# Layer 0's first product as three fp32r products of upper and lower parts, split an item ahead

**Trace summary.** How to read it: one execution, slowest core, us unless ns; L and a number is a source line. 1 busy time by engine, 2 the same in 40 slices (tenths; PEclk the granted TensorE clock), 3 DMA queues, 4 the chain that set the end, 5 groups by cost and what they waited for, 6 DMA issues and landing times. The chain is left out here.

```text
span 1351.9 us, 22457 instructions
## 1 busy us (share of the span) xinstructions
PE 1176.7 (87%) x6584; PEld 858.2 (63%) x6585; DVE 768.8 (57%) x1490; ACT 706.3 (52%) x1385; POOL 472.5 (35%) x515
## 2 busy tenths in 40 slices
PE   4999995464977679999998999999999579999995
PEld 3533331121444447877886777777777479999995
DVE  3715457786988986434332234343342679777773
ACT  2444443763976654543353434455344378777763
POOL 2200000783337666000001133222343247766764
PEclk9999998777988889999998999999999889999998
DMA  6000000100001223223204001101133984555543
GB/s 211 1 0 0 0 0 1 62 0 0 0 4 59 63 62 125 63 70 102 76 0 86 1 33 48 37 13 45 47 104 109 270 282 80 88 92 83 89 68 40
DMA packets 79345, 85.07 MB, mean 63 GB/s; under 512 B 15404, under 2 KB 72228, under 8 KB 79140
## 3 DMA queue, kind: packets, MB, share of 16 engines
q1 hardware_dynamic: 56610, 52.08, 14.0%
q0 software_dynamic: 16608, 27.08, 9.8%
q10 hardware_dynamic: 6050, 4.99, 1.2%
HBM read 52.79 MB, written 31.33 MB: 62 GB/s over the span
## 5 line engine op out<-in xcount | busy, mean ns | idle before, releaser
L1933 POOL DMA_INDIRECT out<-eo,zw x78 | 137.6, 1764 | 51.9 <-DVE eo L2083 39.2
L74 PE MATMUL ex_h<-zxH,w1c 128*128 128x256 f32 x624 | 122.8, 290 | 3.4 <-DVE w1c L2051 1.9
L1511 PE MATMUL l_e<-w2F,h3a 128*64 128x256 f32 x1024 | 115.8, 381 | 0.5 <-issue 0.5
L74 PE MATMUL ex_o<-ewHL,exH 128*128 x624 | 114.0, 283 | 0.0
L74 PEld LDWEIGHTS ex_h<-zxH,w1c 128*128 128x128 f32 x624 | 100.7, 193 | 5.2 <-DVE w1c L2051 3.3
L1834 POOL COPY w2F<-we 128x512 f32 x64 | 38.4, 616 | 179.5 <-PE l_e L1511 167.5
L74 PEld LDWEIGHTS ex_o<-ewHL,exH 128*128 128x128 f32 x624 | 97.3, 192 | 0.0
L1115 ACT ACTIVATE h2H__4216<-l_h,biases 128x512 fp32r<-128x512 f32 x64 | 44.2, 690 | 100.2 <-PE l_h L74 95.2
L1005 PE MATMUL l_h<-gH,w_out 128*128 128x512 f32 x128 | 62.1, 485 | 39.0 <-POOL gL L967 34.2
L1511 PEld LDWEIGHTS l_e<-w2F,h3a 128*64 128x64 f32 x1024 | 71.8, 137 | 37.8 <-issue 2.4
L422 PE MATMUL l_h<-Y,cnw 128*128 128x512 f32 x192 | 89.4, 609 | 2.6 <-PEq L196 2.6
(11 more groups left out here) (324 smaller groups left out, 3230.9 us busy)
## 6 DMA issues: line engine op xcount, KB each, us to landing
cw<-in_c_w SPq DMA_DIRECT2D x64, 256.0 KB, 3.0
zr<-z_rows SPq DMA_DIRECT2D x78, 129.0 KB, 2.7
z_rows<-pad SPq DMA_DIRECT2D x32, 258.0 KB, 5.9
ew<-in_ew POOLq DMA_DIRECT2D x12, 512.0 KB, 10.5
X<-in_xT SPq DMA_DIRECT2D x8, 512.0 KB, 9.1
out<-xt ACTq DMA_DIRECT2D x8, 512.0 KB
cw<-in_c_wT SPq DMA_DIRECT2D x8, 256.0 KB, 7.1
raw_w<-in_f_w SPq DMA_DIRECT2D x2, 1024.0 KB, 6.9
```

The source lines that it names most:

```text
L74: last = nc.tensor.matmul(out, weights[a], data[b], start=start and n == 0, stop=stop and n == len(PARTS) - 1)
L1511: last = nc.tensor.matmul(ps_e[ts(b % 2, SEQ), q % 2, 0:D], m.h3a[:, k, ts(b, SEQ)], w2[q % 2][:, k, columns(b)], start=k == 0, stop=k == ...
L1933: pool.indirect_dma_start(out, bass.IndirectOffsetOnAxis(ap=m.zw[:, p % KEPT, half, 1:2].bitcast(I32), axis=0), m.eo[:, t % RING], None, c ...
```

**Starting point.**

- median of 3 runs: 1359.88 us (1358.04 to 1361.69)
- the profiled execution: its own time, and the span of its trace: 1353.7 us, 1351.9 us
- busy over the span: TensorE, its weight loads, VectorE, ScalarE, GpSimd: 1176.7, 858.2, 768.8, 706.3, 472.5 us
- layer 0's cycles: from 63.7 us to about 235 us
- window 150 to 180 us: busy TensorE, VectorE, ScalarE, GpSimd: 30.00, 12.96, 14.74, 0.00 us
- granted TensorE clock in that window, as a share of full speed: 1.00
- cn_w1's first product in the window 70 to 250 us: TensorE busy: 83.5 us in 183 records

**Computes.**

```python
def _L0_ffn_ref(x, cn_w1, cn_b1, ..., gc_w3, gc_b3, adaptive_range):
    def _coupling_net(h, w1, b1, w2, b2, w3, b3, w4, b4):
        h = _gelu(h @ w1 + b1)          # 256 -> 256: the product that is changed
        h = _gelu(h @ w2 + b2)          # 256 -> 128
        h = _gelu(h @ w3 + b3)          # 128 -> 64
        return jax.nn.sigmoid(h @ w4 + b4)
    ...
    gf = _global_net(x.mean(axis=1, keepdims=True), ...)
    out = x
    for _ in range(3):
        tf = _coupling_net(out, cn_w1, cn_b1, ...)
        combined = 0.7 * gf + 0.3 * tf
        coupling = 0.1 + adaptive_range * (combined - 0.5) * 2.0
        out = out + coupling * _twist(out)
    return out
```

**Change tried.** The 256 x 256 matrix cnw1 is split once, by GpSimd in the block before the cycles, into an upper part (the value rounded to fp32r) and a lower part (the difference, in fp32r). For each chunk of each item ScalarE copies Y to an fp32r upper part yH, and VectorE subtracts it from Y into yL. Both parts have two buffers, by the item's parity, and are made while the item before runs, save for item 0 (and item 1's, made in item 0 too). TensorE's first product is then upper x upper, upper x lower and lower x upper, three fp32r matmuls where there was one fp32 matmul, and it waits for yL in place of the update of Y. The helper `products` and `PARTS` exist already and are used by other layers:

```diff
--- before.py
+++ after.py
@@ -163,6 +163,9 @@
                              ("gcw1", P, KD * 128), ("gcw2", P, 64), ("gcw3", 64, P)):
         place(nc, m, name, [rows, cols], F32, w)
         w += cols * 4
+    for name in ("cnw1H", "cnw1L"):
+        place(nc, m, name, [P, KD, 256], F32R, w)
+        w += KD * 256 * 4
     m.l0_work = w
     place(nc, m, "yt", [P, 2, PAIRS, D], F32, m.l0_work)
     place(nc, m, "cwr", [P, BPC, KD, D], F32, m.l0_work + 16 * KB)
@@ -273,6 +276,12 @@
             for c in range(NC):
                 for slot in COPIED["pool"]:
                     own_matrix(pool, pool.tensor_copy, c, slot)
+            pool.wait_ge(sem.cn_loaded, 16 * 5)
+            first = m.cnw1.rearrange("p (k n) -> p k n", k=KD)
+            pool.tensor_copy(m.cnw1H[:], first).then_inc(sem.cn_high, 1)
+            pool.wait_ge(sem.cn_high, 1)
+            pool.tensor_tensor(m.cnw1L[:], first, m.cnw1H[:].bitcast(F32), ALU.subtract).then_inc(sem.cn_low, 1)
+            pool.wait_ge(sem.cn_low, 1)
 
         @block.scalar
         def _(act):
@@ -398,7 +407,10 @@
             size *= x
         a += size
     assert a <= m.l0_work + 40 * KB
-    cnw1 = m.cnw1.rearrange("p (k n) -> p k n", k=KD)
+
+    place(nc, m, "yH", [P, 2, 2, KD, CH], F32R, m.l0_work + 41 * KB)
+    place(nc, m, "yL", [P, 2, 2, KD, CH], F32R, m.l0_work + 57 * KB)
+    cnw1 = (m.cnw1H, m.cnw1L)
     cnw2 = m.cnw2.rearrange("p (k n) -> p k n", k=KD)
     gcw1 = m.gcw1.rearrange("p (k n) -> p k n", k=KD)
 
@@ -412,14 +424,13 @@
         @block.tensor
         def _(pe):
             def first(j, x):
-                c = chunk(j, x)
-                if j >= NPAIR:
-                    pe.wait_ge(sem.y_upd, 4 * (j - NPAIR) + 2 * x + 2)
+                pe.wait_ge(sem.yl_done, 2 * j + x + 1)
                 for h in range(KD):
                     if j >= 1:
                         pe.wait_ge(sem.h1_act, 4 * (j - 1) + 2 * x + h + 1)
                     for k in range(KD):
-                        last = nc.tensor.matmul(ps_h1[:, x, h], cnw1[:, k, ts(h, P)], m.Y[:, k, ts(c, CH)], start=k == 0, stop=k == KD - 1)
+                        last = products(nc, ps_h1[:, x, h], [w[:, k, ts(h, P)] for w in cnw1],
+                                        [y[:, j % 2, x, k] for y in (m.yH, m.yL)], k == 0, k == KD - 1)
                     last.then_inc(sem.h1_mm, 1)
 
             def second(j, x):
@@ -477,6 +488,14 @@
 
         @block.scalar
         def _(act):
+            def high(j, x):
+
+                if j >= NPAIR:
+                    act.wait_ge(sem.y_upd, 4 * (j - NPAIR) + 2 * x + 2)
+                if j >= 2:
+                    act.wait_ge(sem.h1_mm, 4 * (j - 2) + 2 * x + 2)
+                nc.scalar.copy(m.yH[:, j % 2, x], m.Y[:, :, ts(chunk(j, x), CH)]).then_inc(sem.yh_act, 1)
+
             def first(j, x):
                 for h in range(KD):
                     act.wait_ge(sem.h1_mm, 4 * j + 2 * x + h + 1)
@@ -503,6 +522,8 @@
                         act.wait_ge(sem.cs_done, 2 * (i - 1) + x + 1)
                     nc.scalar.activation(m.th[:, x], ps_th[:, x], ACT.Tanh, bias=sc(m, m.CNB4), scale=0.5).then_inc(sem.th_act, 1)
 
+            high(0, 0)
+            high(0, 1)
             for j in range(NITEMS + 1):
                 if j < NITEMS:
                     first(j, 0)
@@ -513,6 +534,8 @@
                     third(j - 1)
                 if j < NITEMS:
                     first(j, 1)
+                if j + 1 < NITEMS:
+                    high(j + 1, 0)
                 if j == 0:
                     act.wait_ge(sem.g_mm, 2)
                     nc.scalar.activation(m.g2[0:64, :], ps_th[0:64, 0, ts(1, BATCH)], ACT.Gelu, bias=bias(m, "gc_b2", rows=64)).then_inc(sem.g_act, 1)
@@ -520,6 +543,8 @@
                     second(j, 0)
                 if j >= 1:
                     fourth(j - 1)
+                if j + 1 < NITEMS:
+                    high(j + 1, 1)
                 if j < NITEMS:
                     second(j, 1)
                 if j == 0:
@@ -528,11 +553,22 @@
 
         @block.vector
         def _(dve):
+            def low(j, x):
+
+                if j < NITEMS:
+                    dve.wait_ge(sem.yh_act, 2 * j + x + 1)
+                    nc.vector.tensor_tensor(m.yL[:, j % 2, x], m.Y[:, :, ts(chunk(j, x), CH)], m.yH[:, j % 2, x].bitcast(F32),
+                                            ALU.subtract).then_inc(sem.yl_done, 1)
+            low(0, 0)
+            low(0, 1)
+            low(1, 0)
+            low(1, 1)
             dve.wait_ge(sem.g_act, 3)
             nc.vector.tensor_scalar(m.coupl_b[:], m.tg[:], sc(m, m.GMUL), sc(m, m.TENTH), ALU.mult, ALU.add).then_inc(sem.coupl_b, 1)
             dve.wait_ge(sem.coupl_b, 1)
             for i in range(NITEMS):
                 last = i >= NITEMS - NPAIR
+                low(i + 2, 0)
                 for x in range(2):
                     c = chunk(i, x)
                     dve.wait_ge(sem.th_act, 2 * i + x + 1)
@@ -542,6 +578,7 @@
                         for h in range(KD):
                             xc = m.X[:, h, ts(c, CH)]
                             nc.vector.tensor_tensor(xc, xc, m.Y[:, h, ts(c, CH)], ALU.add).then_inc(sem.x1_part, 1)
+                low(i + 2, 1)
                 for x in range(2):
                     c = chunk(i, x)
                     dve.wait_ge(sem.cs_done, 2 * i + x + 1)
@@ -2101,7 +2138,7 @@
             steps(dve, body)
 
 
-L0_SEMS = """prepared ids_loaded cw_loaded cn_loaded cwr_pool cwr_dve cwr_act prep_pool prep_load prep_pe prep_hot prep_dve tok_mm tok_act y_added turn_mm
+L0_SEMS = """cn_high cn_low yh_act yl_done prepared ids_loaded cw_loaded cn_loaded cwr_pool cwr_dve cwr_act prep_pool prep_load prep_pe prep_hot prep_dve tok_mm tok_act y_added turn_mm
 h1_act h1_mm g_act sums g_mm h2_act h2_mm h3_act h3_mm th_act th_mm coupl_b cs_done t_done y_upd x1_part x1_sum""".split()
 L1_SEMS = """raw_loaded du_c_pool w1_loaded l1_const lap du_a lap_mm win_q win_t win_m win_mm du_u us_edge du_d du_c w1_scale wout_m
 wout_q w1_dve w1_rec us_mid du_b du_done du_max q_done hid_act hid_mm q_int q_high q_dve hid_max g_round g_mm1
```

**Forecast.** TensorE was taken to bound layer 0's cycles. A gain of 16.8 us less losses of 2.5 (start), 2.4 (items 8 and 9) and 0.5 (ScalarE's copy) gave 11.4 us, so 1348.5 us, range 1343.5 to 1354.

**Effect.** Change in run time: -0.95%.

| | before | after |
|---|---|---|
| median of 5 runs, us | 1359.95 (1358.04 to 1361.96) | 1346.61 (1344.39 to 1349.86) |
| ratio after / before, 95% interval | | 0.9905 [0.989, 0.9921] |
| the profiled execution: its own time, and the span of its trace, us | 1353.7, 1351.9 | 1346.61, 1344.9 |
| block of the cycles, from its first instruction to VectorE's first of layer 1, us | 63.70 to 235.55: 171.85 | 64.39 to 223.06: 158.67 |

The kernel is 13.3 us faster, 0.95%; the interval of the ratio is 10.7 to 15.0 us. The profiled execution of before was a quick one, 6 us under the median of its runs, so the two spans are only 7.0 us apart. The stage that was changed is compared inside the traces instead: its block is 171.85 - 158.67 = 13.18 us shorter. The rest of the trace is 6.2 us longer after; two traces of different executions do not tell whether that is more than chance.

What follows compares the result with a forecast made beforehand.

Steps and rivals of the forecast that it cites:

- TensorE bounds the stage, before and after: Layer 0's cycles: TensorE is busy throughout, at full clock, and the other engines wait for it.
- 0.70 us for a chunk, 16.8 us in all: First product of each of 24 chunks: twelve fp32r matmuls take 2.72 us against 3.42 by bare spacings.
- 2.5 us lost at the start: Start of the cycles: nothing lies ahead of the first copy and subtraction, so TensorE starts 2.5 us later.
- 2.4 us lost in items 8 and 9: VectorE's four additions to X precede the second chunk's lower part, which comes about 0.8 and 1.6 us late.
- 0.5 us for ScalarE's copy ahead of the second Gelu: Copy between two Gelus: the second would end near 2.75 of 2.87 us; 0.5 us counted for all items.
- The split of the matrix is hidden: Block before the cycles: GpSimd's split of the matrix ends before VectorE's last sums.
- The strongest way to a slower kernel: Copies and subtractions outlast their estimates, stopping TensorE 1.5 us in every item; with the start, about 1363 us.

**Why the prediction of 1348.5 us held, and which of its terms was wrong.**

The kernel took 1346.61 us, 13.3 us less than the 1359.95 us before; forecast were 1348.5 us and 11.4 us less. The main cause is what TensorE streams in a chunk's first product: eight records of fp32, 0.43 us apart, took 3.53 us, and twelve fp32r matmuls, 0.23 us apart, take 2.86 us. With every copy, subtraction and wait of the change kept but the product fp32 again, the kernel took 1358.01 us against 1356.14 us before on the same chip (ratio 1.0019 [1.0009, 1.0029]): the whole gain hangs on that product.

The Trainium skill, page "FP8 and Floating Point Precision", section "TensorE Precision Notes", says that true fp32 is four passes through the array, high and low part of either operand with each other. The trace agrees with that count: an fp32 matmul of 512 columns takes 2 x 0.43 = 0.86 us, 3.8 times the 0.227 us of an fp32r one. What each pass multiplies it does not show. By the page, the new code makes three of these four products itself and leaves out low times low.

Point by point:

- **TensorE bounds the stage, before and after: right.** It was busy 30.00 of 30 us in the middle of the stage before. After, the plain items come 11.42 us apart in place of 12.76, which is what two chunks' products of 2.86 in place of 3.53 us make (1.34 us). With one of the three products left out, they came 9.59 us apart, so TensorE still set the pace.
- **0.70 us for a chunk, 16.8 us in all: nearly.** It is 0.67 us for a chunk, so 12 x 1.34 = 16.1 us. The bare spacings fell short on both sides: eight fp32 records were put at 3.42 us where the product took 3.53, and twelve fp32r matmuls at 2.72 us where it took 2.86. Most of the 0.14 us stands at its start, where the first two matmuls are 0.34 us apart.
- **2.5 us lost at the start: right.** Nothing lies ahead of the first copy and the first subtraction, and TensorE began 2.45 us behind the block's start, where it had begun 0.04 us behind it: 2.41 us. With that one split made in the block before, TensorE began 0.17 us behind the block's start and the cycles took 156.05 us in place of 158.67: 2.3 us of it can be had back. The other 0.4 us of that difference are a shorter stretch at TensorE's lower clock, which the kernel without the later items' copies and subtractions had as well, with its first split where it was. The durations were estimated at 1.1 and 1.25 us from those for 512 columns, and were 1.04 and 1.22 us. The Trainium skill, page "VectorE: DVE Perf Modes", section on the TRN2 errata, gives (N + 151) / 0.96 ns for an fp32 tensor-tensor addition on VectorE; the estimate by it for 1,024 columns is 1224 ns, and the trace's mean over the 24 subtractions is 1224 ns.
- **2.4 us lost in items 8 and 9, where VectorE adds to X and the lower part comes 0.8 and 1.6 us late: wrong in size; this is the step that failed.** The lower part held TensorE up by 0.15 us in each, 0.3 us in all. That these are the items where TensorE waits for it was right; that VectorE's work would not fit into them was not. The prediction gives no working for the 0.8 us. The lengths of its records give it: two of 0.75 us, twelve of 0.68 us and two subtractions of 1.25 us are 12.2 us, 0.8 us more than an item. But the operations start closer together, those on 512 columns 0.60 us apart where a record is 0.68 us long, and VectorE's work on such an item took 10.8 us (10.83 us from coupling to coupling where one of the three products was left out, and it had no break). And if the second item is 1.6 us late because it takes over the lateness of the first, TensorE loses 1.6 us in all, not 0.8 + 1.6. In the kernel after:

```profile
181.46 1.26 ACT L523 ACTIVATE th<-l_th,scal 128x512 f32<-128x512 f32 x2 [0.38 <-PE l_th L461]
182.18 0.75 DVE L575 SCALAR_TENSOR_TENSOR cs<-th,scal,coupl_b 128x512 f32<-128x512 f32 x1 [0.63 <-ACT th L523]
182.84 1.29 DVE L580 TENSOR_TENSOR X<-X,Y 128x512 f32<-128x512 f32 x2
184.05 0.75 DVE L575 SCALAR_TENSOR_TENSOR cs<-th,scal,coupl_b 128x512 f32<-128x512 f32 x1
184.71 1.29 DVE L580 TENSOR_TENSOR X<-X,Y 128x512 f32<-128x512 f32 x2
185.92 1.22 DVE L560 TENSOR_TENSOR yL<-Y,yH 128x1024 fp32r<-128x1024 f32 x1
187.05 0.68 DVE L585 TENSOR_TENSOR t<-cs,Y 128x512 f32<-128x512 f32 x1
187.19 0.50 PE L74 MATMUL l_h<-yH,cnw1H 128*128 128x512 f32 x1
...
191.85 1.13 PE L461 MATMUL l_th<-h3F,cnw 64*128 64x512 f32 x4
...
193.74 0.75 DVE L575 SCALAR_TENSOR_TENSOR cs<-th,scal,coupl_b 128x512 f32<-128x512 f32 x1 [0.63 <-ACT th L523]
```

  Two additions on X take 1.21 us from start to start (182.84 to 184.05), not 1.37. The lower part is done at about 187.14 us, and TensorE, which came free at 187.03, starts at 187.19. VectorE was not full: it waited 0.63 us for the tanh at 182.18 and again at 193.74. What held TensorE up was a path through three engines: from a fourth product (180.28) over the tanh, the coupling and the additions to the lower part and TensorE's next start (187.19) it is 6.91 us, and from there to the next fourth product (191.85) 4.66 us. That makes 11.57 us, 0.15 us more than a plain item.
- **0.5 us for ScalarE's copy ahead of the second Gelu: nothing was lost.** The Gelu behind the copy was expected to end 2.75 us into the 2.87 us that TensorE spends on other work; it ended 2.61 us into them (181.08, from 178.47), so the margin is 0.26 us. In this item the copy runs from 179.26 to 180.29, TensorE's product is done at about 180.3, and the Gelu starts at 180.39, 1.92 us behind that product's start; before it was 1.92 us as well (86.45 and 88.37, in item 1):

```profile
178.67 0.69 ACT L504 ACTIVATE h1F<-l_h,biases 128x512 f32<-128x512 f32 x1 [0.68 <-PE l_h L74]
179.26 1.03 ACT L497 CAST yH<-Y 128x1024 fp32r<-128x1024 f32 x1
...
180.39 0.69 ACT L510 ACTIVATE h2F<-l_h,biases 128x512 f32<-128x512 f32 x1
```

  With the copies and subtractions of all items but the first two left out, the plain items still came 11.42 us apart, so they cost TensorE nothing there.
- **The split of the matrix is hidden: right.** GpSimd's subtraction ran from 57.04 to 58.36 us, and the work of its block ended with VectorE's sums at 63.9 us.
- **The strongest way to a slower kernel, 1.5 us of waits in every item, did not come about**, since the copy and the subtraction took no longer than estimated.

Why the forecast came so near is in part luck. By the measured terms it would have been 16.1 - 2.4 - 0.3 = 13.4 us instead of 11.4: the losses were set 2.7 us too high, and the gain, 0.7 us too high as well, made up for some of that.

The sum as measured in the block: 2.41 us lost at the start; 1.77 us gained up to the first third product, where part of the work runs at 1.2 GHz; 13.28 us gained over ten items; 0.54 us in the drain. That makes 13.18 us, of the 13.3 us by which the medians differ. The tail behind the last third product is the same 15.83 us in either kernel (219.72 to 235.55, 207.23 to 223.06), for VectorE's updates of X set it (after, it works without a break from 205.3 to 222.5 us).

**What to carry to other kernels.**

Where TensorE is the bound and computes in fp32, three fp32r products of upper and lower parts are a fifth shorter than one fp32 product (2.86 against 3.53 us here), and the splits cost nothing here in the items where they were made an item ahead on engines with room. Look where the pipeline has nothing ahead of it: the first split cost 2.4 us of time at the start, and could be made in the block before. Add up an engine's operations by the distance of their starts, not by the lengths of their records, when the question is whether it will be late, and follow the path of the data through the other engines too: here an engine with 0.6 us of idle time in an item still came 0.15 us late.

**What the runs showed of the hardware that was not expected.**

- Records of VectorE on 512 fp32 columns are 0.68 us long but start 0.60 us apart, so each overlaps the next by about 0.08 us; over the 14 operations on 512 columns of a late item that is 1.1 us.
- TensorE's stretch at 1.2 GHz, from its first matmul of the cycles on, was 3.4 us before, where TensorE had been idle for 2.6 us, 4.2 us after and 4.6 us with the product fp32 again, both behind 5.05 us of idle time, and 3.4 us with the first split early (2.8 us idle). But with the copies and subtractions of all items but the first two left out it was also 3.4 us, behind 5.05 us of idle time, so the idle time alone does not set it. The windows show that the clock had fallen at different moments of the idle time: about 2.6 us ahead of the first matmul after, 3.4 us ahead of it with the later copies left out, and only about as it began before and with the split early. What sets that moment is open; it is worth 0.4 to 0.6 us here. The Trainium skill, page "TensorE: Matmul & The Clock Gate", has the idle array at 1.2 GHz and the busy one at 2.4 GHz, in Part 1; the granted clock of 0.50 and then 1.00 agrees with these two levels.
- GpSimd's subtraction of 1,024 columns took 2.36 us, against 1.22 us on VectorE.
